# Differential attention: the product with V turned back by plain transposes in the ring of turned scores, the maxima alone in the bank of single scores

**Profile.** The page is one execution under the profiler, slowest core; times in us unless marked ns, Lnnn a source line. Parts: engine busy times, 40 slices in busy tenths (PEclk is TensorE's granted clock), DMA queues, the critical chain, the costliest instruction groups (busy, mean ns, idle before and its releaser), DMA issues. The chain is left out here.

```text
span 3062.7 us, 59855 instructions
## 1 busy us (share of the span) xinstructions
PE 2432.3 (79%) x20642; PEld 1547.4 (51%) x20734; DVE 2066.7 (67%) x3483; ACT 1554.0 (51%) x2600; POOL 927.3 (30%) x1361
## 2 busy tenths in 40 slices
PE   3599999999957978858779879558888888866667
PEld 1466666666634845637547548322332333344554
DVE  4588888888868668658697486465666565645444
ACT  1466666666635545438555355214444444543443
POOL 1434434434246134200181261112222222212220
PEclk7699999999979999979899899767787778788999
DMA  8566666666412011000120120141111111100000
GB/s 205 128 142 142 144 143 143 142 144 145 119 53 62 8 42 33 9 4 1 44 69 6 26 51 7 52 151 43 31 42 42 40 33 42 37 10 9 9 9 22
DMA packets 248946, 197.74 MB, mean 65 GB/s; under 512 B 60916, under 2 KB 214024, under 8 KB 246504
## 3 DMA queue, kind: packets, MB, share of 16 engines
q1 hardware_dynamic: 248264, 194.80, 25.6%
q10 hardware_dynamic: 544, 1.08, 0.2%
HBM read 114.79 MB, written 62.01 MB: 58 GB/s over the span
## 5 line engine op out<-in xcount | busy, mean ns | idle before, releaser
L2636 ACT ACTIVATE dh_probT<-dh_tt 128x1024 f32<-128x1024 f32 x288 | 291.4, 1028 | 368.8 <-PE dh_tt L2408 368.8
L772 DVE TENSOR_REDUCE ah_negmax<-ah_scores 128x1 f32<-128x1024 f32 x256 | 313.5, 1224 | 8.8
L2569 DVE TENSOR_REDUCE dh_tile_max<-dh_sa 128x8 f32<-128x1024 f32 x192 | 234.7, 1222 | 111.2 <-PE dh_sa L2373 110.7
L817 ACT ACTIVATE ah_prob<-ah_scores,ah_negmax 128x1024 f32<-128x1024 f32 x256 | 284.3, 1110 | 19.0 <-DVE ah_negmax L772 14.2
L669 PE MATMUL ah_turned<-ident_s,ah_prob 128*128 128x128 f32 x2048 | 276.0, 278 | 7.9 <-DVE ah_probT L757 7.4
L801 ACT ACTIVATE ah_probT<-ah_turned 128x512 f32<-128x512 f32 x256 | 153.5, 599 | 236.5 <-PE ah_turned L669 236.4
L847 POOL TENSOR_TENSOR ah_far<-ah_masks,ah_raw 128x512 f32<-128x512 f32 x128 | 134.1, 1048 | 418.2 <-ACT ah_raw L807 413.4
L669 PEld LDWEIGHTS ah_turned<-ident_s,ah_prob 128*128 128x128 f32 x2048 | 234.6, 147 | 22.1 <-issue 15.9
L2437 PE MATMUL dh_outp<-dh_probT,dh_v 128*32 128x512 f32 (+3 forms) x1536 | 234.9, 656 | 3.3 <-ACT dh_outT L2641 2.5
L1247 POOL TENSOR_TENSOR ffn_work<-ffn_work 128x512 f32<-128x512 f32 x128 | 182.9, 1448 | 78.5 <-DVE ffn_work L1209 78.5
L757 DVE COPY ah_probT<-ah_turned 128x512 f32<-128x512 f32 x256 | 175.5, 685 | 30.8 <-PE ah_turned L669 30.7
(11 more groups left out here) (424 smaller groups left out, 5823.7 us busy)
## 6 DMA issues: line engine op xcount, KB each, us to landing
aa_win<-ah_band SPq DMA_DIRECT2D x128, 256.0 KB, 4.2
ah_pwin<-aa_win SPq DMA_DIRECT2D x128, 192.0 KB, 3.3
ah_cwin<-aa_win SPq DMA_DIRECT2D x128, 192.0 KB, 3.6
ffn_v_prev<-ffn_v_own SPq DMA_DIRECT2D x28, 520.0 KB, 4.6
dh_q_s<-df_qh SPq DMA_DIRECT2D x64, 96.0 KB
dh_k_s<-df_kh SPq DMA_DIRECT2D x64, 96.0 KB
dh_q_t<-df_qh SPq DMA_DIRECT2D x64, 96.0 KB, 2.4
dh_k_t<-df_kh SPq DMA_DIRECT2D x64, 96.0 KB, 2.5
```

Source lines behind the costliest of these rows:

```text
L772: dve.tensor_reduce(negmax[:, s % 2:s % 2 + 1], row, AX.X, ALU.max, negate=True).then_inc(max_ready, 1)
L817: act.activation(prob[:, s % 2, :], scores[:, s % 2, :, :].rearrange("p b c -> p (b c)"), ACT.Exp, bias=negmax[:, s % 2:s % 2 + 1], accum_ ...
L2569: dve.tensor_reduce(dst, src, AX.X, ALU.max).then_inc(s_max, 1)
L2636: act.activation(probT[:, j], tt[:, (TS * par + j) % 2], ACT.Exp).then_inc(exp_done, 1)
```

**Old kernel.**

- time, median of 3 runs: 3058.29 us (3056.12 to 3058.9)
- the profiled execution's own time: 3064.45 us
- its span in the trace: 3062.7 us
- mean granted TensorE clock: 0.882
- PE busy, share of the span: 2432.3 us, 79%
- DVE busy: 2066.7 us, 67%
- ACT busy: 1554.0 us, 51%
- POOL busy: 927.3 us, 30%

**Computes.**

```python
def _L1_attn_a_ref(X, Wq, Wk, Wv, Wo, lambda_q1, lambda_k1, lambda_q2, lambda_k2, rms_scale):
    ...
    Q = (X @ Wq).reshape(B, N, H, 2 * Dh).transpose(0, 2, 1, 3)
    K = (X @ Wk).reshape(B, N, H, 2 * Dh).transpose(0, 2, 1, 3)
    V = (X @ Wv).reshape(B, N, H, 2 * Dh).transpose(0, 2, 1, 3)
    Q1, Q2 = (Q[..., :Dh], Q[..., Dh:])
    K1, K2 = (K[..., :Dh], K[..., Dh:])
    ...
    A1 = jnp.einsum('bhqd,bhkd->bhqk', Q1, K1) * scaling
    A2 = jnp.einsum('bhqd,bhkd->bhqk', Q2, K2) * scaling
    A1 = jnp.where(causal, A1, neg_inf)
    A2 = jnp.where(causal, A2, neg_inf)
    attn = jax.nn.softmax(A1, axis=-1) - lam[None, :, None, None] * jax.nn.softmax(A2, axis=-1)
    O = jnp.einsum('bhqk,bhkd->bhqd', attn, V)
    ...
```

**Patch.** The matrix product `add_parts` goes. In its place `turn_out` makes eight plain transposes of `outT` into slot 1 of the ring `tt`, between the turned scores' units 6 and 7; `ORDER` gives every head the same slots. ScalarE copies the 17 used columns of each part to `sums` in SBUF. VectorE adds the two softmax sums and inverts them there; GpSimd adds the parts, multiplies by the inverse and adds the two maps. `outT` has two buffers. The bank `sb` now holds single scores and turned maxima only. The maxima are turned, and copied by VectorE, earlier in a head; units 5 and 6 stand together, and several single-score units change place. The scores' matmuls contract 64 rows of a map instead of 48 or 51, the further rows being cleared to zero (in `q_s`, `k_s`, `q_t`).

```diff
-    TROWS = DF_STACK + MAX_ROWS
+    ORDER = tuple((j if j < 7 else j + 1) % 2 for j in range(TS))
 ...
-        gather = st.sb("gather", [P, 2 * DF_OUT])
+        sums = st.sb("sums", [P, QT, 2, 2, DF_OUT])
+        total = st.sb("total", [P, QT, 2])
 ...
-        outT = st.sb("outT", [P, 2, 512])
+        outT = st.sb("outT", [P, 2, 2, 512])
 ...
-                            rows = slice(m * M2, m * M2 + DF_STACK)
+                            rows = slice(m * M2, m * M2 + M2)
 ...
                 def s_b(h, par, k):
                     if k == 0:
-                        since(pe, ctx_kept, h - 2)
+                        since(pe, m_kept, h)
                         since(pe, s_max, UNITS * h)
-                    elif k == 1:
-                        since(pe, m_kept, h)
-                        pe.wait_ge(s_max, UNITS * h + 2)
                     else:
                         pe.wait_ge(s_max, UNITS * h + 2 * k)
 ...
                 def turn_max(h):
+                    pe.wait_ge(s_max, UNITS * (h + 1))
                     pe.wait_ge(m_split, h + 1)
 ...
-                    since(pe, exp_done, TS * h + j - 1)
-                    slot, col = (TS * par + j) % 2, 0
+                    since(pe, exp_done, TS * h + (j if j == 7 else j - 1))
+                    if j == 8:
+                        since(pe, sums_kept, h)
+                    slot, col = ORDER[j], 0
 ...
-                            rows = slice(m * M2, m * M2 + TROWS)
+                            rows = slice(m * M2, m * M2 + M2)
 ...
-                def add_parts(h):
+                def turn_out(h, par, n):
                     pe.wait_ge(out_kept, 2 * h + 2)
+                    pe.wait_ge(exp_done, n)
                     for t in range(QT):
-                        mm = pe.matmul(sb[:, t * 2 * DF_OUT:(t + 1) * 2 * DF_OUT], outT[:, t // 4, t % 4 * P:(t % 4 + 1) * P],
-                                       gather[:], start=True, stop=True)
-                    mm.then_inc(gathered, 1)
+                        mm = pe.transpose(tt[:, 1, t // 4, t % 4 * P:(t % 4 + 1) * P],
+                                          outT[:, par, t // 4, t % 4 * P:(t % 4 + 1) * P], ident[:])
+                    mm.then_inc(out_turned, 1)
 ...
                     times_v(h, par, 0)
                     T(5)
-                    if prev:
-                        if more:
-                            pe.wait_ge(s_max, UNITS * (n1 + 1))
-                        add_parts(h - 1)
+                    T(6)
+                    times_v(h, par, 1)
+                    if more:
+                        turn_max(n1)
                     if more2:
                         s_b(n2, p2, 0)
-                    times_v(h, par, 1)
-                    T(6)
+                    if prev:
+                        turn_out(h - 1, 1 - par, TS * h + 6)
                     if more2:
                         s_a(n2, p2, 1)
-                    if more:
-                        turn_after(n1, more2)
                     T(7)
+                    times_v(h, par, 2)
                     if more2:
                         s_b(n2, p2, 1)
-                        s_a(n2, p2, 2)
-                    times_v(h, par, 2)
                     T(8)
                     if more2:
+                        s_a(n2, p2, 2)
+                    times_v(h, par, 3)
+                    if more2:
                         s_b(n2, p2, 2)
-                    times_v(h, par, 3)
 ...
+                dve.memset(q_s[:], 0.0).then_inc(s_cleared, 1)
+                dve.memset(k_s[:], 0.0).then_inc(s_cleared, 1)
 ...
-                def keep_ctx(h):
-                    dve.wait_ge(gathered, h + 1)
-                    src = sb[:, 0:QT * 2 * DF_OUT].rearrange("p (t m e) -> p t m e", t=QT, m=2)
-                    since(dve, ctx_kept, h)
-                    dve.reciprocal(rinv[:].rearrange("p t (m o) -> p t m o", o=1), src[:, :, :, DF_V:DF_OUT]).then_inc(inverted, 1)
-                    dve.wait_ge(inverted, h + 1)
-                    since(dve, ctx_added, h)
-                    over = rinv[:].rearrange("p t (m o) -> p t m o", o=1).to_broadcast([P, QT, 2, DF_V])
-                    dve.tensor_tensor(parted[:], src[:, :, :, 0:DF_V], over, ALU.mult).then_inc(ctx_kept, 1)
+                def invert(h):
+                    dve.wait_ge(sums_kept, h + 1)
+                    since(dve, scaled, h)
+                    dve.tensor_tensor(total[:], sums[:, :, :, 0, DF_V], sums[:, :, :, 1, DF_V], ALU.add).then_inc(totalled, 1)
+                    dve.wait_ge(totalled, h + 1)
+                    dve.reciprocal(rinv[:], total[:]).then_inc(inverted, 1)
 ...
                         take(n2, p2, 0, 0)
-                    if prev:
-                        keep_ctx(h - 1)
+                    if more:
+                        keep_max(n1, i if par == 0 else i + 1, p1)
                     if more2:
                         take(n2, p2, 0, 1)
                         take(n2, p2, 1, 0)
-                    if more:
-                        keep_max(n1, i if par == 0 else i + 1, p1)
+                        take(n2, p2, 1, 1)
+                    if prev:
+                        invert(h - 1)
                     if more2:
-                        take(n2, p2, 1, 1)
                         take(n2, p2, 2, 0)
                         take(n2, p2, 2, 1)
 ...
+                def keep_sums(h):
+                    act.wait_ge(out_turned, h + 1)
+                    since(act, inverted, h)
+                    since(act, parts_added, h)
+                    src = tt[:, 1].rearrange("p b (t m o e) -> p (b t) (m o) e", t=4, m=2, o=2)[:, :, :, 0:DF_OUT]
+                    act.activation(sums[:].rearrange("p t m o e -> p t (m o) e"), src, ACT.Copy).then_inc(sums_kept, 1)
 ...
-                    keep_out(h, 0)
+                    keep_out(h, par, 0)
+                    if prev:
+                        keep_sums(h - 1)
                     for j in range(7, TS):
                         exponent(h, par, j)
 ...
                 def add_maps(h):
-                    pool.wait_ge(ctx_kept, h + 1)
+                    pool.wait_ge(sums_kept, h + 1)
+                    since(pool, ctx_added, h)
+                    pool.tensor_tensor(parted[:], sums[:, :, :, 0, 0:DF_V], sums[:, :, :, 1, 0:DF_V], ALU.add).then_inc(parts_added, 1)
+                    pool.wait_ge(inverted, h + 1)
+                    pool.wait_ge(parts_added, h + 1)
+                    over = rinv[:].rearrange("p t (m o) -> p t m o", o=1).to_broadcast([P, QT, 2, DF_V])
+                    pool.tensor_tensor(parted[:], parted[:], over, ALU.mult).then_inc(scaled, 1)
+                    pool.wait_ge(scaled, h + 1)
                     pool.tensor_tensor(ctx[:, :, h, :], parted[:, :, 0, :], parted[:, :, 1, :], ALU.add).then_inc(ctx_added, 1)
```

More of the change, by code:

```diff
@@ L2291, in diff_heads @@
         outp = st.ps("outp", [P, 512])
-        mask_loaded, cast, cleared = st.sem("mask_loaded"), st.sem("cast"), st.sem("cleared")
+        mask_loaded, cast, cleared, s_cleared = (st.sem(n) for n in ("mask_loaded", "cast", "cleared", "s_cleared"))
         s_loaded = [st.sem(f"s_loaded{i}") for i in range(2)]
@@ L2298, in diff_heads @@
         t_done, exp_done, masked, pv_done = (st.sem(n) for n in ("t_done", "exp_done", "masked", "pv_done"))
-        out_kept, gathered, inverted, ctx_kept, ctx_added = (st.sem(n) for n in (
-            "out_kept", "gathered", "inverted", "ctx_kept", "ctx_added"))
+        out_kept, out_turned, sums_kept, totalled, inverted, parts_added, scaled, ctx_added = (st.sem(n) for n in (
+            "out_kept", "out_turned", "sums_kept", "totalled", "inverted", "parts_added", "scaled", "ctx_added"))
         v_clear, v_placed, gate_passed = st.sem("v_clear"), st.sem("v_placed"), st.sem("gate_passed")
@@ L2346, in _ @@
                 sp.dma_start(mask[:], d["causal"]).then_inc(mask_loaded, 16)
-                sp.dma_start(gather[:], cst["gather_maps"]).then_inc(mask_loaded, 16)
+                sp.wait_ge(s_cleared, 2)
                 load_s(0, 0)
@@ L2507, in s_a0 @@
                     score(lambda m: sa[:, m, :], 3, range(2), par)
[L2509 to L2514, removed]
                 pe.wait_ge(cast, 2)
-                pe.wait_ge(mask_loaded, 32)
+                pe.wait_ge(mask_loaded, 16)
                 wait_s(0, 0, 0)
@@ L2530, in _ @@
                 s_a0(1, 1)
+                turn_max(0)
                 s_b(1, 1, 0)
                 s_a(1, 1, 1)
-                pe.wait_ge(s_max, UNITS + 2)
-                turn_max(0)
                 s_b(1, 1, 1)
@@ L2540, in _ @@
                 times_v(G - 1, 1, 5)
-                add_parts(G - 1)
+                turn_out(G - 1, 1, TS * G)
             @block.vector
             def _(dve):
-                dve.wait_ge(mask_loaded, 32)
+                dve.memset(q_s[:], 0.0).then_inc(s_cleared, 1)
+                dve.memset(k_s[:], 0.0).then_inc(s_cleared, 1)
+                dve.wait_ge(mask_loaded, 16)
```

(25 more changed lines are left out.)

**Predicted.** TensorE in program order was taken to bound each 20.49 us head; -0.95 us at unchanged clocks and 0.55 us from the clock made -1.5 us, over about 31 heads -46 us: 3012 us, range 2962 to 3078.

**Outcome.** Run time went down by 4.3%.

The changed kernel took 2924.32 us (median of four runs, 2923.16 to 2929.68), the kernel before, beside it, 3058.6 us (3056.12 to 3060.04): 134 us less; the ratio of the runs is 0.9565, 95% interval 0.9549 to 0.9582. The profiled execution took 2929.68 us, its span is 2927.9 us.

A forecast was written before the change was run, and what follows sets the result against it.

The forecast's parts named there:

- TensorE in program order bounds a head: Middle of the heads: TensorE, running units in program order, bounds a head of 20.49 us, so idle time and clock matter.
- The stop behind the copy of the maxima: TensorE's stop of 0.74 us, estimated to become 0.5 us with the maxima turned earlier: -0.24 us a head.
- the stop of 0.90 us behind VectorE's product: TensorE's stop while the bank of single scores waits for VectorE's product; removed by the change, -0.90 us a head.
- The transposes: 16 short matmul records of 1.97 us become 16 transpose records of 128 columns, 2.16 us: +0.19 us a head.
- GpSimd's longer chain: Two more GpSimd operations ahead of the last causal masks may give some of the gain back; no size set.
- the sum without the clock: Two stops' gains and the transposes' cost at unchanged clocks: -0.90 - 0.24 + 0.19 = -0.95 us a head.
- the clock's term: Part of the 9.70 us at granted clock 0.50 was expected to run at full clock, counted as 0.55 us a head.
- the prediction's own price of 0.5 us a tenth: Each tenth of the 9.70 us stretch regained at full clock was taken to be worth some 0.5 us.
- The way to slower: Clock falls before the transposes, which take twice 2.16 us: +1.2 us over 31 heads, 3095 us; chance of slower 0.28.
- The 64 rows: Score matmuls contracting 64 rows: the added zero rows were said to add no columns; no time was counted.

**Why the time fell by more than the prediction said.**

The main cause: in the kernel before, TensorE's clock fell to half once in every head, behind the 34-column products and the stops of 0.7 to 1.0 us that followed them, and the change leaves no such place, so that the clock stays at 1.00 through the middle of the heads (about 0.80 before). Two things have to go for that, the stop behind those products and the stop in which the next head would wait for the rows of its maxima, which appears once the first is gone. Four kernels show it, all with the old products, the old bank and one `outT` buffer:

| | maxima late, as before | maxima turned early |
|---|---|---|
| stop left idle | 3061.7 us, granted clock about 0.80 | 3061.8 us, about 0.80 |
| stop filled with dead transposes | 3093.6 us, 0.81 to 0.93 by stretches of 100 us, with a new wait of 2 us a head for the rows | 2970.0 us, 1.00 |

Either step alone gains nothing, and both together gain 92 us with no work taken away: 3061.76 - 2970.04, of the change's 134. How the clock fell in the kernel before is seen in stretches of 1.5 us (start and end, length, busy time and records of TensorE, its weight loads, VectorE, ScalarE and GpSimd, then granted clock, DMA share, GB/s). TensorE is busy with the thin products until about 2313.9, stops for 0.9 us, and comes back at half clock:

```profile
2312.00:2313.50 1.50, 1.50 (x16) 1.50 (x14) 0.32 (x1) 1.02 (x1) 0.99 (x4) 1.00 0.00 0
2313.50:2315.00 1.50, 0.60 (x5) 0.42 (x4) 0.68 (x2) 0.00 (x0) 0.02 (x1) 0.82 0.00 0
2315.00:2316.50 1.50, 1.50 (x11) 0.33 (x12) 0.69 (x1) 0.00 (x0) 0.43 (x1) 0.50 0.00 0
2316.50:2318.00 1.50, 1.50 (x9) 0.37 (x5) 0.56 (x1) 0.98 (x2) 0.00 (x0) 0.50 0.00 0
```

That is one kind of head, with some 10 us at half clock. The heads before and behind it are of another kind, and the two kinds take turns: there the clock holds over the stop behind VectorE's product, falls only in the next one, where TensorE waits for the copy of the maxima, and stays down for some 7 us. TensorE's timeline of the head before shows it (a unit of the same size takes 0.39 us and then 0.60), and two stretches of it:

```profile
2294.67 0.39 PE L2373 MATMUL dh_sb<-dh_k_s,dh_q_s 48*128 48x512 bf16 x1 [0.81 <-DVE dh_parted L2590]
...
2297.66 0.60 PE L2373 MATMUL dh_sb<-dh_k_s,dh_q_s 48*128 48x512 bf16 x1 [1.02 <-DVE dh_max_rows L2580]
```

```profile
2294.60:2296.60 2.00, 1.93 (x18) 0.66 (x18) 1.11 (x3) 0.63 (x1) 0.46 (x1) 1.00 0.00 0
2297.70:2304.10 6.40, 6.40 (x36) 1.49 (x36) 2.52 (x3) 1.77 (x3) 1.45 (x5) 0.50 0.09 27
```

The 0.50 and 1.00 are the levels of 1.2 and 2.4 GHz. A short stop alone did not bring the fall in these runs: the changed kernel keeps stops of 0.89 us and 0.82 us in every head, and its clock stays at 1.00. The Trainium skill, "TensorE: Matmul & The Clock Gate", section "A second HAM failure mode: psum-queue depth-cycling", tells of a kernel whose TensorE idles briefly but often between groups of matmuls and whose clock swings between the two levels; this trace agrees, with one fall and one rise in every head before and none in the middle of the heads after (2070 to 2550 us).

Point by point:

- That TensorE in program order bounds a head, and that idle time and clock decide, was right.
- The stop behind the copy of the maxima was forecast at 0.5 us and measured 0.48; the stop of 0.90 us behind VectorE's product went, as forecast.
- The transposes were mis-sized. The prediction took 16 records of 0.135 us, 2.16 us, as many as the f32 products had before, which were two each. An f32 transpose is one record: eight took 1.10 us, 0.87 less than the thin products and not 0.19 more.
- That GpSimd's longer chain might give some back was right in kind, and no number was set for it: TensorE waits 0.82 us a head for the causal mask behind it, and that chain itself waits 1.6 us a head for VectorE's inverse.
- With these, the sum without the clock is -0.90 - 0.26 - 0.87 + 0.82 = -1.21 us a head, against a forecast of -0.95. Measured were 20.49 - 15.95 = 4.54 us. The remainder, 3.33 us, agrees with the 3.23 us that dead work in place of the idle stop gave in the pair of kernels that differs in that alone. TensorE's busy time says the same: 86.0% of 20.49 us is 17.62 us a head before, 85.0% of 15.95 us is 13.55 after; of the 4.07 us less, 0.87 are the transposes, and 3.20 are other work done at a higher clock.
- So the step that failed is the clock's term. The prediction let about a tenth of the slow stretch of 9.70 us come back to full clock, 0.55 us a head; all of it did, and that was worth 3.2 to 3.3 us. (At the prediction's own price of 0.5 us a tenth it would be 4.85. The price came from one head: in every second one the slow stretch lasts some 7 us, and idle time does not shrink with the clock: 0.77 of the 9.70 us were idle, and 1.02 of the 6.10 us that the same work took at 1.00.) The clock was treated as a quantity that follows the work in proportion. In these runs a stretch is at one level or at the other: with both stops gone the clock is kept through whole heads (1.00 in each 100 us), and in the kernel before it is lost in every one (0.79 to 0.81). Averages between these come from falls that are shorter or rarer.
- The way to slower, transposes at half clock, did not come about: they run at 1.00, and even 34-column products in their place, as long as the old ones at 1.97 us, left the clock at 0.98 and the time at 2963.59 us; no stop follows them there.
- The 64 rows, of which the prediction said that they add no columns, neither cost nor gave anything: the change without them took 2929.85 us, a ratio to the kernel before of 0.9562 beside 0.9565.

The other 42 us (134 less 92) can be read from the two traces. The kernel in which dead work removes both stops takes 17.23 us a head, the changed one 15.95: 1.28 us less, some 40 us over 31 heads. TensorE is busy for 89.1% of the first, 15.35 us, and for 13.55 us of the second: 1.79 us less, for the dead transposes of 1.20 us are gone and the transposes of 1.10 us stand for products of 1.97. Its idle time is 0.51 us more, and the wait of 0.82 us for the mask is the new part of it. The shorter transposes were also taken back by themselves: with thin products of 1.97 us in their place the changed kernel took 34 to 39 us more, in one run. GpSimd's wait was not taken away in any run, nor were the maxima put back late in the changed kernel.

**What to carry to other kernels.**

Where a trace shows a stretch of every period at half the granted clock, look at what stands just ahead of it, here thin products and then a stop, and price the stop's removal at the whole stretch, with a case for "nothing" beside it: here the clock was kept through whole heads or lost in every one, and the kernels in between (0.81 to 0.93) gained 22 us or lost 32. Read more than one period first, since two kinds of head took turns here. Then ask which transfer or copy would be late if that stretch ran twice as fast: a stop that the slow clock hides (here 2.1 us for the rows of the maxima) undoes the gain, and must go in the same change. Dead work in the place of an idle stop is a cheap test of both, before a schedule is rebuilt.

**What the hardware showed that was not expected.**

- Nine transposes of a constant, 1.20 us of dead work in place of as much idle time, held TensorE at 1.00 instead of about 0.80 and made the kernel 3.0% faster. The Trainium skill, "TensorE: Matmul & The Clock Gate", section "Part 4: PE-mode transpose", says that transposes do not count as a busy TensorE in the same way and do not bring the full clock. Here the measurement goes against that: they did not stand alone, but in the place of the stop they were enough. No run shows a long stretch of transposes by itself in these heads.
- An f32 product of 34 columns costs 1.97 / 8 = 0.25 us at full clock, and an f32 transpose of 128 columns 1.10 / 8 = 0.14 us: the thinner operation is the dearer one. The first is two records in the trace, the second one.
- 64 rows instead of 48 and 51, the added rows all zero, raised the granted clock of the kernel before from about 0.80 to about 0.86 and took 0.8% off its time (ratio 0.9921), with nothing else moved. Why the clock rose is open. One thing that ate into the gain is seen: in 11 of 20 heads TensorE then waited for the rows of the maxima, 11.4 us in all of 400. In the changed kernel there is nothing left for the rows to give.
- The clock fell neither in stops of 0.8 to 0.9 us by themselves (two in each head of the changed kernel, at 1.00) nor, but for one head in seven, with thin f32 products by themselves (0.98). It fell in every head where a stop came right behind such products (0.79 to 0.88 by stretches of 100 us), in that stop or some 3 us later, in the next.
